# VectorE takes the low half of a step's score tile ahead of both max tiles of the step

### What does this kernel compute?

```python
xn = _layernorm(x, axis=-1)
# attention, 16 heads
q = q * cos + rotate_half(q) * sin + fenc
k = k * cos + rotate_half(k) * sin + fenc
dots = jnp.einsum('bhid,bhjd->bhij', q, k) * scale
attn = jax.nn.softmax(dots, axis=-1)
out = jnp.einsum('bhij,bhjd->bhid', attn, v)
...
s = out @ w_out.T + b_out
g = _silu(routed_experts(xn) + shared_experts(xn))   # top 8 of 64
x = x + s * g
```

### What does the change do?

VectorE's share of step L's work begins with `low_probs(Ln, g)`, the subtraction for step L+2. Before, it stood between the first and the second item of the step. The order of everything on the other engines is as it was.

```diff
                     Ln = L + LEAD - 1
                     work = items(U, s, last)
-                    for n, it in enumerate(work):
+                    if not (last and Ln >= PAIR_STEPS):
+                        low_probs(Ln, g)
+                    for it in work:
                         aux(it, k, g, hn, False, 1 - hd % 2)
                         k += 1
-                        if n == 0 and not (last and Ln >= PAIR_STEPS):
-                            low_probs(Ln, g)
-                    if not work and not (last and Ln >= PAIR_STEPS):
-                        low_probs(Ln, g)
```

### What did one profiled run look like?

How to read it: one execution, slowest core, us unless ns; L and a number is a source line. 1 busy time by engine, 2 the same in 40 slices (tenths; PEclk the granted TensorE clock), 3 DMA queues, 4 the chain that set the end, 5 groups by cost and what they waited for, 6 DMA issues and landing times.

```text
span 1393.9 us, 42019 instructions
## 1 busy us (share of the span) xinstructions
PE 1340.3 (96%) x17459; PEld 886.7 (64%) x17459; DVE 1191.8 (86%) x2142; ACT 1198.9 (86%) x1910; POOL 1148.2 (82%) x1187
## 2 busy tenths in 40 slices
PE   7899899999999999999999999999999999999997
PEld 5687655666665666666666666666666666666665
DVE  6758779798989889998989898989898899989883
ACT  3776569899899989998899999998999899989986
POOL 3776659898898889897989798888988898979866
PEclk9999999999999999999999999999999999999998
DMA  7000202121121202020302021111212020202101
GB/s 260 1 1 19 52 12 50 32 48 35 34 51 26 56 17 68 17 65 11 74 10 69 6 53 32 47 35 30 54 25 58 17 67 17 65 10 72 33 2 32
DMA packets 38797, 57.91 MB, mean 42 GB/s; under 512 B 9232, under 2 KB 20912, under 8 KB 37808
## 3 DMA queue, kind: packets, MB, share of 16 engines
q1 hardware_dynamic: 38608, 55.24, 15.7%
HBM read 12.09 MB, written 1.05 MB: 9 GB/s over the span
## 4 chain that ended last, share of the span: by engine, by line
PE 58%; POOL 15%; ACT 12%; DVE 9%; issue 4%; DMA 1%; SPq 0%; POOLq 0%; ACTq 0%; DVEq 0%
PE ps_s L654 10%; PE ps_a L469 9%; PE ps_s L655 9%; POOL pl L1240 8%; PE ps_o L682 5%; PE ps_o L681 5%; PE ps_o L679 5%; ACT ph L832 5%; ACT pf L840 3%; ACT ps_s L843 3%; DVE max_p L985 2%; PE ps_a L492 2%; POOL turn L1220 2%; POOL swapped L1218 2%; POOL qk_lo L1212 2%
## 5 line engine op out<-in xcount | busy, mean ns | idle before, releaser
L1240 POOL TENSOR_TENSOR pl<-pf,ph 128x512 f16<-128x512 f32 x640 | 730.9, 1159 | 140.8 <-ACT pf L840 136.9
L985 DVE TENSOR_REDUCE max_p<-ps_a 128x1 f32<-128x512 f32 x1024 | 688.6, 682 | 94.1 <-PE ps_a L469 81.8
L832 ACT ACTIVATE ph<-ps_s 128x1024 f16<-128x1024 f32 x512 | 530.0, 1035 | 89.6 <-PE ps_s L655 84.9
L679 PE MATMUL ps_o<-v,ph 128*128 128x65 f16 x4096 | 447.8, 192 | 1.6 <-POOL pl L1240 1.5
L681 PE MATMUL ps_o<-v,ph 128*128 128x64 f16 x4096 | 448.3, 193 | 0.0
L682 PE MATMUL ps_o<-v,pl 128*128 128x65 f16 x4096 | 446.9, 192 | 0.0
L679 PEld LDWEIGHTS ps_o<-v,ph 128*128 128x128 f16 x4096 | 380.5, 96 | 67.6 <-POOL pl L1240 2.2
L681 PEld LDWEIGHTS ps_o<-v,ph 128*128 128x128 f16 x4096 | 376.3, 96 | 69.1 <-issue 0.6
L654 PE MATMUL ps_s<-qm,km 128*128 128x512 f16 x1024 | 388.6, 379 | 11.4 <-DVE pl L1122 8.7
L655 PE MATMUL ps_s<-qm,km 66*128 66x512 f16 x1024 | 390.5, 381 | 0.0
L469 PE MATMUL ps_a<-km,qm 128*128 128x512 f16 x1024 | 389.0, 380 | 1.3 <-DMA qm<-qk_lo 0.5
(11 more groups left out here) (165 smaller groups left out, 1466.0 us busy)
## 6 DMA issues: line engine op xcount, KB each, us to landing
swapped<-turn SPq DMA_DIRECT2D x256, 64.0 KB, 2.1
km<-qk_hi SPq DMA_DIRECT2D x32, 128.0 KB, 2.4
qm<-qk_hi SPq DMA_DIRECT2D x32, 128.0 KB, 2.4
qm<-qk_lo SPq DMA_DIRECT2D x32, 128.0 KB, 2.4
km<-qk_hi SPq DMA_DIRECT2D x64, 64.0 KB, 2.1
qm<-qk_hi SPq DMA_DIRECT2D x16, 256.0 KB, 3.5
km<-qk_lo SPq DMA_DIRECT2D x16, 256.0 KB, 4.1
w_sb<-w SPq DMA_DIRECT2D x2, 1280.0 KB, 7.1
```

Of the source, the lines that this page charges most:

```text
L679: mm(dst[:, 0:OW], ph[:, L % 4, c], v_sb[a][:, kt, 0:OW], start=(kt == 0 and qt == 0), stop=False, skip_group_check=True)
L832: nc.scalar.activation(ph[:, L % 4, :].rearrange("p (i q) -> p i q", i=2), ps_s[:, L % 2, :, :], ACT.Exp, scale=SCALE)\
L985: V.tensor_reduce(max_p[:, U % 2, qt, kc:kc + 1], src, AX.X, ALU.max).then_inc(aux_free, 1)
L1240: G.tensor_tensor(pl[:, L % 4, c], pf[:, n % PF, :], ph[:, L % 4, c], ALU.subtract).then_inc(pl_pool, 1)
```

### How long did it take before?

| | |
|---|---|
| time, median of 3 | 1396.23 us (1394.26 to 1399.29) |
| profiled execution's own time | 1395.65 us |
| its span | 1393.9 us |
| busy PE, ACT, DVE, POOL | 96%, 86%, 86%, 82% |
| chain that ended last | PE 58%, POOL 15%, ACT 12%, DVE 9%, issue 4% |
| granted TensorE clock | 0.995 of full speed |

### Did it help?

Slower: a run takes 1.0% more time than it did.

The changed kernel takes 1409.38 us (1409.17 to 1412.08) against 1395.64 us, the median of four runs of the kernel before: 1.0102 times as long, 95% interval 1.009 to 1.0115. The profiled execution took 1409.32 us, its span is 1407.4 us. So the change costs 13.7 us.

The account below looks back on a forecast made before the run. The prediction took no engine alone to set the attention's pace, with TensorE, VectorE and ScalarE waiting for each other. From 1396 us it took off 12 us for earlier release and added 6 us for VectorE's idling: 1390 us, range 1372 to 1411.

Parts of the forecast that it names:

- What bounds the kernel: In the attention no engine alone sets the pace; TensorE waits 35.6 us for subtractions, 14.8 us for reduced max tiles.
- The gain: where VectorE lags, the subtraction comes 0.58 us sooner, 12 us in all: At tile 0's scores, TensorE is released earlier: 78 waits, at most 35.6 us, a third of it estimated, 12 us.
- The bank is mostly wanted only after the scores: The bank freed by the delayed reduction is mostly wanted after tile 0's scores, so most of the 0.58 us is kept.
- The cost: VectorE idles up to 0.70 us where it had caught up, 6 us in all: Where VectorE had caught up, it idles for the exponential and both reductions end later; 6 us, under the 14.8 us.
- The way to the other side: Half of 384 shared steps lose 0.6 us, 115 us; an eighth, 14 us, comes through: 1410 us; slower by over 0.3%: 0.3.

Follow-up runs that it names:

- two kernels that also had some of the waits: New order only in steps 1-5, 7, 8, 10, 11, 15, 18: 1401.4 us; the same without step 10: 1402.56 us; kernel before: 1396.91 us.

### Why was the prediction wrong?

The forecast was a gain of 6 us, 1390 us; measured were 13.7 us of loss, 1.0102 times the time before (1.009 to 1.0115).

**The cause.** The change puts a subtraction whose exponential is not there yet ahead of a reduction that could run. VectorE works in program order. A head has 32 steps, and heads come in pairs, an even one first; in step 0 of an even head VectorE now stands at the subtraction for an exponential that is 0.56 us away, while before it reduced a max tile in that time. Behind this stands a projection of 1.3 us on an engine that has next to no slack in steps 0 to 15 of a head (before the change, busy for 36.4 of 37.6 us there in one even head, and for 30.0 of 36.0 us in steps 16 to 31), so the 0.6 us come back three steps on, where TensorE wants a bank from it: its waits for a reduced max tile went from 14.8 to 84.7 us. With the new order in only steps 0 and 9 of each head's 32 the kernel took 1407.81 us against 1395.11 us, 12.7 us more; with the old order put back in these two steps and the new one everywhere else it took 1401.33 us, so that 6.2 us stayed. With the new order in steps 1 to 5 and 11, where it leaves VectorE no new wait, it took 1.0002 times the time before (0.9988 to 1.0015), and with step 7 added, which puts one wait of 0.62 us ahead of a projection in every odd head, 1.0023 times (1.001 to 1.0036). In the traces the odd heads then took 0.57 us more in steps 0 to 15, and the even heads, where the same swap leaves no such wait, took nothing more. The wait, not the swap, is the cost; only in step 10 the swap has a price of its own, 0.21 us a head in the traces of two kernels that also had some of the waits.

Open is how the loss of the odd heads divides. Their projection in step 0 is 0.60 us late too, but the added idle time stands in step 30 of the head before (1.45 us against 0.22), and with the old order in steps 0 and 9 they still took 0.82 us more, of 1.24 us. No run separated the steps from which that comes.

The Trainium skill, "PSUM — Partial Sum Buffer", section "Engine vs sequencer instructions", says that "ScalarE/VectorE/GpSimdE queues are strict FIFO". The trace agrees: a max tile that VectorE had reduced ahead of the subtraction before was left lying for 0.56 us while it waited for the exponential.

**Step by step.**

- *What bounds the kernel.* That no engine alone sets the pace, and that TensorE and VectorE wait for each other, was right. What was missing is that the stretches differ: steps 0 to 15 of a head are the ones where VectorE has no slack; in steps 16 to 31 it has more. The totals of the waits, summed over both, hid this. With the new order in steps 16 to 31 alone VectorE waited 98.0 us for exponentials instead of 16.2, and the kernel took 1.0016 times the time before (1.0003 to 1.003).
- *The gain: where VectorE lags, the subtraction comes 0.58 us sooner, 12 us in all.* This step failed. It took the lag as given and moved one instruction in it. But the lag grows by as much as the subtraction moves up: after the first projection of an even head the next subtraction started at 659.21 us, and the kernel before, laid over it, has it at 659.22. Where the subtraction really came sooner, as with the new order in steps 1 to 5 and 11, the exponential came 0.32 to 0.51 us sooner at one step and as much later at the next. There TensorE's waits for the subtraction fell by 12 us, the very size of the forecast gain, but its waits for a reduced max tile rose by 17 us, and 1.0002 times the time before says that the term was worth nothing.
- *The bank is mostly wanted only after the scores.* Right in a step behind one with two items, wrong behind one with three: there the first max tile, which TensorE makes ahead of the scores, takes the bank of the reduction that was moved back. This step failed as well, and in those waits of 17 us it took the gain back: with the full change TensorE's waits for a reduced max tile went from 14.8 to 84.7 us.
- *The cost: VectorE idles up to 0.70 us where it had caught up, 6 us in all.* The mechanism was right; its size was put at under half. Two such steps of a head cost 12.7 us by themselves, and the change as a whole 13.7 us.
- *The way to the other side*, half of 384 steps losing 0.6 us, of which an eighth comes through, ended at 1410 us, 0.6 us from the measurement. Its mechanism is the one found, but not its sum: not an eighth of all waits comes through, but some of them nearly whole and the others not at all. That the number is so near is partly luck.

What came back: steps 16 to 31 of the even heads took 0.55 us less than before with the change. It is no gain of the order, since with the new order in those steps alone they took 0.01 us more, and untouched they took 0.52 us less when only steps 0 and 9 were changed. Before the change TensorE waited there for the maxima that GpSimd splits (7.8 us in 7 waits, after it 5.1 us in 7); that GpSimd, which is behind by then, catches up while steps 0 to 15 take longer is a guess that no run tested.

### What carries over to other kernels?

On an engine that works in order, put the instruction whose input comes last behind work that is ready, even when that instruction is the one others wait for: moved ahead it starts no sooner, and the ready work pays. Before you count on "released earlier", check row by row that its input had been there already, and ask of each new wait whether a long item stands behind it in a stretch without slack; a total of waits over stretches with and without slack answers neither. The Trainium skill, "Perfetto Trace Analysis", section "Optimization Strategy", tells to look at gaps within the regime of interest; here the regimes are the two halves of a head, and 98.0 us of VectorE's waits for exponentials, nearly all in one of them, went with 1.0016 times the time, and two steps in the other with 1.0086 times.

### What did the runs show of the hardware?

The engines repeat themselves closely within an execution. Steps 0 to 15 of heads 1, 3, 5, 7, 9, 11 and 13 took 1.24 or 1.25 us more than before in every one of them, while the runs of these two kernels spread by 3 and 5 us. So a difference of 0.2 us in one step, far under what the times can tell, could be read from one trace of each kernel, step by step. Steps 16 to 31 of the even heads are the exception: there the difference went from 0.31 us more to 0.68 us less.
